# Issuing the query stack's loads right behind the stores of the query parts

## The diff under test

The function that loads both stacks is split in two. The six query loads are issued as soon as the two stores of the query parts have landed: ahead of the shift's move (layer 2) and ahead of the wait for, and the stores of, the key parts. The six key loads stay where all twelve were. The same transfers are issued, with the same sizes and signals.

```diff
--- before.py
+++ after.py
@@ -409,11 +409,19 @@
                 sp.dma_start(dst[n, part].rearrange("(m p) t -> p m t", p=P),
                              hl[:, part, :, 0:N].bitcast(F32)).then_inc(parts_stored.sem, 16)
 
-            def load_stacks(L, slot, n):
-
+            def load_queries(L, slot, n):
+                sp.wait_ge(parts_stored.sem, parts_stored.at(L, n, 32))
+                sp.wait_ge(scores_made.sem, scores_made.at(L, n - 2))
+                load_parts(slot, n, L, [(q_stack, q_d[L], (0, 0, 1))])
+
+            def load_keys(L, slot, n):
                 sp.wait_ge(parts_stored.sem, parts_stored.at(L, n))
                 sp.wait_ge(scores_made.sem, scores_made.at(L, n - 2))
-                for stack, src, order in ((q_stack, q_d[L], (0, 0, 1)), (k_stack, k_d[L], (0, 1, 0))):
+                load_parts(slot, n, L, [(k_stack, k_d[L], (0, 1, 0))])
+
+            def load_parts(slot, n, L, parts):
+
+                for stack, src, order in parts:
                     for par in range(2):
                         for i, part in enumerate(order):
                             rows = slice((3 * par + i) * HD, (3 * par + i + 1) * HD)
@@ -440,12 +448,13 @@
                 if n is not None:
                     for part, ready in ((0, qh_ready), (1, ql_ready)):
                         store_parts(L, n, part, qhl, ready, q_d[L], S)
+                    load_queries(L, 1 - slot, n)
                 if L == 2 and m is not None:
                     move_shifts(2, slot, m)
                 if n is not None:
                     for part, ready in ((0, kh_ready), (1, kl_ready)):
                         store_parts(L, n, part, khl, ready, k_d[L], KN[L])
-                    load_stacks(L, 1 - slot, n)
+                    load_keys(L, 1 - slot, n)
                 if L == 1 and p is not None:
                     sp.wait_ge(x2_ready.sem, x2_ready.at(1, p))
                     sp.dma_start(tokens(x2_d[p]), x2[:]).then_inc(x2_stored.sem, 16)
```

## What the kernel has to compute

```python
x = x + tanh(g_xattn[0]) * L0_xattn(layernorm(x), ctx, ctx, mask)            # layer 0
x = x + tanh(g_ffn[0])   * L0_ffn(layernorm(x))                              # layer 0: gated recurrence
x = x + tanh(g_xattn[1]) * L1_xattn(layernorm(x), ctx, ctx, fside, mask)     # layer 1
x = x + tanh(g_ffn[1])   * L1_ffn(layernorm(x))                              # layer 2: attention + experts

# each attention, 16 heads of 16:
q = split_heads(query @ wq + bq); k = split_heads(key @ wk + bk); v = ...
attn = softmax(q @ k^T / sqrt(16) (+ mask))        # L0 clips to +-100, L1 multiplies by fside
out = (attn @ v) merged @ wo + bo
# L1_ffn: self-attention over x, plus the top-2 of 8 experts:
moe_out = sum_e combine[e] * (x @ W_experts[e] + b_experts[e])
```

## The kernel as it stood

| | before |
|---|---|
| time, median of 3 runs (lowest to highest) | 3161.36 us (3156.3 to 3162.63) |
| the profiled execution: its time / its span | 3141.2 us / 3139.5 us |
| TensorE (PE) busy | 2768.2 us, 88% of the span |
| VectorE (DVE) busy | 2021.2 us, 64% |
| ScalarE (ACT) busy | 1269.6 us, 40% |
| chain that ended last | PE 56%, DVE 13%, DMA 12% (of it `k_stack<-k_d` 8%, `q_stack<-shift_t` 2%), issue 9%, SPq 7% |
| `q_d<-qhl` store, 256 KB | 192 issued, 2.2 us to landing (median) |
| `q_stack<-q_d` load, 128 KB | 576 issued, 4.7 us to landing |
| `k_stack<-k_d` load, 128 KB (layer 2) | 192 issued, 7.5 us to landing |
| `k_stack<-k_d` load, 60 KB (layers 0 and 1) | 384 issued, 5.9 us to landing |
| 2552 to 2562 us, layer 2, while the loads move | DMA 122 to 124 GB/s |

### Profiler output for the unedited kernel

The page is one execution under the profiler, slowest core; times in us unless marked ns, Lnnn a source line. Parts: engine busy times, 40 slices in busy tenths (PEclk is TensorE's granted clock), DMA queues, the critical chain, the costliest instruction groups (busy, mean ns, idle before and its releaser), DMA issues.

```text
span 3139.5 us, 63715 instructions
## 1 busy us (share of the span) xinstructions
PE 2768.2 (88%) x19784; PEld 2122.6 (68%) x19784; DVE 2021.2 (64%) x4484; ACT 1269.6 (40%) x2724; POOL 1038.7 (33%) x1176
## 2 busy tenths in 40 slices
PE   2899998998999957999999995799999999999998
PEld 2677777877777745776776764566666666666665
DVE  5656666566566536777777775466666666666665
ACT  1333333333333313343343332345555455554554
POOL 2234334334343244444444441122222222222221
PEclk8999999999999979999999998899999999999999
DMA  5554544544545317778777773445544455544552
GB/s 143 109 103 99 107 93 106 107 97 100 101 99 108 58 49 147 164 160 164 161 157 163 159 161 96 88 89 104 100 96 94 89 100 101 98 94 94 99 104 52
DMA packets 351726, 346.33 MB, mean 110 GB/s; under 512 B 120008, under 2 KB 329072, under 8 KB 351536
## 3 DMA queue, kind: packets, MB, share of 16 engines
q1 hardware_dynamic: 318576, 251.58, 43.7%
q0 software_dynamic: 30288, 92.08, 10.5%
q10 hardware_dynamic: 2800, 1.88, 0.2%
HBM read 219.56 MB, written 124.78 MB: 110 GB/s over the span
## 4 chain that ended last, share of the span: by engine, by line
PE 56%; DVE 13%; DMA 12%; issue 9%; SPq 7%; ACT 2%; POOL 2%; DVEq 0%; ACTq 0%; POOLq 0%
PE score L1122 22%; PE dense L1122 15%; PE work L1122 11%; DMA k_stack<-k_d 8%; DVE top L861 6%; PE o_ps L1122 6%; SPq L421 5%; SPq L431 2%; DVE qhl L836 2%; DMA q_stack<-shift_t 2%; PE work L1134 1%; DVE score L883 1%; PE work L1252 1%; ACT probs L664 1%; DVE xn L828 1%
## 5 line engine op out<-in xcount | busy, mean ns | idle before, releaser
L664 ACT ACTIVATE probs<-score 120x512 f32<-120x512 f32 (+1 forms) x1024 | 601.6, 599 | 791.9 <-PE score L1122 783.1
L861 DVE TENSOR_REDUCE top<-score 128x4 f32<-128x480 f32 (+1 forms) x1024 | 660.8, 669 | 397.9 <-PE score L1122 389.3
L1122 PE MATMUL score<-k_stack,q_stack 96*128 96x240 f32 (+1 forms) x1536 | 485.5, 390 | 52.3 <-DMA k_stack<-k_d 28.0
L1122 PE MATMUL dense<-parts_w,turned_parts 128*128 128x512 f32 (+1 forms) x1920 | 493.3, 376 | 0.5 <-DVE att L905 0.5
L1122 PE MATMUL score<-q_stack,k_stack 96*120 96x256 f32 (+1 forms) x2048 | 445.9, 305 | 18.3 <-DMA q_stack<-shift_t 17.3
L1122 PEld LDWEIGHTS score<-q_stack,k_stack 96*120 96x120 f32 (+1 forms) x2048 | 316.4, 186 | 167.2 <-issue 104.6
L883 DVE TENSOR_SCALAR score<-score 120x512 f32<-120x512 f32 x256 | 175.5, 697 | 327.5 <-PE score L1122 327.4
L1122 PEld LDWEIGHTS score<-k_stack,q_stack 96*128 96x128 f32 x1536 | 298.0, 196 | 130.1 <-DVE top L861 63.6
L1122 PEld LDWEIGHTS dense<-parts_w,turned_parts 128*128 128x128 f32 x1920 | 327.0, 190 | 57.5 <-issue 13.0
L1122 PE MATMUL dense<-turned_parts,parts_w 128*128 128x256 f32 x2304 | 312.8, 286 | 7.5 <-POOL turned_parts L515 7.5
L1122 PE MATMUL score<-shift_t,sel 128*120 128x256 f32 x1024 | 300.2, 375 | 0.0
(11 more groups left out here) (168 smaller groups left out, 4420.9 us busy)
## 6 DMA issues: line engine op xcount, KB each, us to landing
q_stack<-q_d SPq DMA_DIRECT2D x576, 128.0 KB, 4.7
q_d<-qhl SPq DMA_DIRECT2D x192, 256.0 KB, 2.2
k_stack<-k_d SPq DMA_DIRECT2D x192, 128.0 KB, 7.5
k_stack<-k_d SPq DMA_DIRECT2D x384, 60.0 KB, 5.9
x_d<-y SPq DMA_DIRECT2D x64, 256.0 KB, 2.2
x_in<-x_d POOLq DMA_DIRECT2D x64, 256.0 KB, 5.9
x_res<-x_d POOLq DMA_DIRECT2D x64, 256.0 KB, 4.8
k_d<-khl SPq DMA_DIRECT2D x64, 256.0 KB, 2.2
```

Of the source, the lines that this page charges most:

```text
L664: act.activation(probs[0:KQ[L], u % NPR, :], score[0:KQ[L], u % 2, :], ACT.Exp, scale=SCALE)\
L861: dve.tensor_reduce(top[:, t, heads * j:heads * (j + 1)], score[:, u % 2, 0:heads * keys].rearrange("p (h k) -> p h k", h=heads), AX.X, AL ...
L1122: return pe.matmul(dst, lhs, rhs, start=start, stop=stop, skip_group_check=True)
```

## Forecast, written ahead of the run

The prediction took TensorE, busy 88% of the span, to bound the kernel. Layer 1 +38 us, layer 2 +13 us and layer 0 0 gave about +50 us, shaded to 3200 us, range 3155 to 3245.

## Measured

Run time went up by 3.8%.

The changed kernel takes 3279.2 us (median of 4 runs, 3266.43 to 3284.47) beside 3158.83 us for the kernel before on the same chip: a ratio of 1.0375, 95% interval 1.0339 to 1.0411. It is 120 us slower.

What follows compares the result with a forecast made beforehand.

Steps and rivals of the forecast that it cites:

- the sign: Whole kernel: slower, with a chance of 0.73 for slower by over 0.2%, 0.10 for within 0.2%.
- layer 1 had almost no slack: Layer 1, before the change: last key load lands near 1537.2 us, TensorE reads the stacks at 1537.65 us without a wait.
- the step that failed first: Layer 1: last key load lands at 1538.8 us, 1.2 us late, exposed in each of 32 steps, +38 us.
- The shading: Whole kernel: sum of about +50 us shaded to 3200 us, as the layer 1 margin may be read too tightly.
- Layer 2: Layer 2: key stack wait goes, -18 us; shift's rows land about 1 us later, +31 us; net +13 us.
- Layer 0: Layer 0: several microseconds of slack, so a cost of 0.
- The way to the other side: Small transfers slip past query loads, only layer 2's 18 us gained, 3143 us; faster by over 0.2% had chance 0.17.

## Afterwards

### Why the prediction had the sign right and the size wrong

**Main cause, shown.** The 768 KB of query loads were put in front of two smaller transfers that somebody waits for: the key parts' stores in layer 1, whose landing gates the key loads, and the shift's rows in layer 2. In layer 1 the stores' landing rose from 1.9 to 5.5 us, the key stack came 2.3 us late in nearly every step, and this part alone cost 92 us of 120 (3244.22 beside 3152.17 us). With the change in layer 2 alone the kernel took 3182.35 us, +30 us. With the same order of issues in all layers, but query loads of an eighth of the size, the landing was 2.0 us and the order cost 4 us (3126.62 beside 3122.42 us). So it is the traffic ahead that costs, not the place in SyncE's program.

**That layer 1 had almost no slack: right.** The forecast read that the key loads landed just before TensorE used them (1537.2 and 1537.65 us), and that a later landing would be exposed in every step. Between 1200 and 1880 us the kernel before waited 1.5 us in all for the key stack. The changed one waited 67.4 us in 29 steps.

**How late: the step that failed first. +38 us forecast for layer 1, +92 us measured with the change in layer 1 alone.** The forecast had the key stack 1.2 us late a step; it was 2.3 us, and the wait for it rose by 66 us in the steady part of layer 1. In the layer 1 step that begins at 1516 us of the changed kernel's profile the key stores had landed 12.5 us after the query stores began (12.0 forecast), and the last key load came 3.9 us behind the end of the issues (3 forecast, and no row stood behind that figure; the forecast's own terms add up to 1538.6 us, 0.2 less than it wrote). Each of these is a small error in a landing time of about 18 us, but the loss is only what sticks out past the slack, so the errors doubled it.

**The clock: the second step that failed, missing from the sum.** The forecast priced a wait by its length alone. TensorE's granted clock, 1.00 on the mean of the steady parts of layers 1 and 2 before, fell to 0.50, the 1.2 GHz level, for some 3 us behind some of the new pauses, in the same layer 1 step after 2.3 us of idling and 1 us of work. A pair of matmuls there took 0.95 us instead of 0.56. Between the two profiled executions TensorE was busy 49.1 us longer for the same instructions. With the change in layer 1 alone it was 33.4 us, in layer 2 alone 16.6 us; with small query loads, and so without the new pauses, nothing (2767.1 beside 2768.2 us). These figures are upper ends, as the profiled execution of the kernel before (3141.2 us) was faster than its median (3158.83 us): the waits grew by 95.5 us in all, and the medians differ by 120, which leaves the clock about 25 us, an estimate that takes the waits as long in the timed executions as in the profiled ones.

**The shading: the wrong way.** The forecast's parts add up to +51 us, 3212 us; it was taken down to 3200 us because the layer 1 margin might be read too tightly. The margin was as tight as read, and the loss larger than the sum.

**Layer 2: right in its sign, mis-sized, +13 us forecast and +30 us measured.** The gain came as forecast: 15.5 us less waiting for the key stack (18 forecast). The shift's rows were forecast 1 us late a step, +31 us; the wait for them rose by 40.3 us, with up to 16.6 us of clock on top. Why they come late was put too narrowly as well. The forecast had them queue behind the query loads on the same queue; issued from ScalarE's own queue they landed no sooner (4.55 us after the last issue, with key stores just ahead too; 3.44 us in the changed kernel). And with all loads in their old place and the moves on ScalarE's queue, the last move took 3.45 us beside query loads that SyncE issued 0.03 us ahead of it, 1.93 us in the kernel before. So traffic on one queue holds up a transfer on another. This agrees with the Trainium skill, DMA: Bandwidth & Descriptors, "Issuing engines are not separate DMA queues": transfers of all issuing engines "run on the same 16 DMA engines and interleave with each other". The same page of the Trainium skill, under "Queues, rings and completion order", says that the write which signals a transfer's end lands only after every earlier write of its engine, across queues. That would hold a small move until the bulk ahead of it is written; the runs are in line with it but do not prove it. Whether the order within the one queue adds to the delay in the changed kernel was not separated.

**Layer 0: right.** The costs of layers 1 and 2 alone add up to 122 us, beside 120 us for the change in all three; each is known to about 10 us.

**The way to the other side** (small transfers slip past the query loads, and only layer 2's 18 us is gained, 3143 us) did not happen. With query loads of 16 KB no store or shift was delayed, but there the late order was as fast (3122.42 beside 3126.62 us).

**What stays open.** How the delay of the shift's rows splits between query loads and key stores was not separated. Nor is it known why the clock fell behind some of the pauses and not behind all: in layer 1 of the changed kernel the pause before 1535.40 us, 2.32 us long, was followed by a stretch at 0.50, the next one, 2.44 us long and before 1562.10 us, was not. And the clock's part is known only as between about 25 and 49 us.

### What to carry to other kernels

Before issuing a bulk load earlier, look at what small transfer is issued behind or beside it and who waits for that one: a store that gates a later load inherits what is left of the drain of the bulk ahead of it (here 1.9 became 5.5 us). Moving the small transfer to another queue did not help here; sending it first does. And where a DMA lands just before TensorE needs it, price a new pause of 2 us at more than 2 us: here the clock added between a quarter and a half to 95.5 us of waiting.

### What the runs showed of the hardware

- Small transfers were delayed by bulk traffic from another queue too: the last of four 8 KB moves landed 1.93 us after its issue behind an idle stretch, 3.44 us behind 768 KB on SyncE's queue, 3.45 us from ScalarE's otherwise empty queue with 768 KB of loads issued on SyncE's from 0.03 us ahead of it, and 4.55 us from ScalarE's with 768 KB of loads and 512 KB of stores issued just before on SyncE's.
- A pause of 2.32 us on TensorE was followed by a stretch at a granted clock of 0.50 that ended after some 3 us of work. A pause of 2.44 us one step later was not. In the kernel before, with waits for the stacks and the shift of at most 1.4 us in the steady part of layer 2, the mean clock there was 1.00, with one short dip near 2280 us; with the same order in layer 2 and waits of at most 1.6 us (the change in layer 1 alone) it was 0.99.
